# Reciprocal of the softmax sums in four parts, and up-projection results copied out of PSUM half by ScalarE and half by VectorE

### Which function is being tuned?

```python
# x: (2, 4096, 4096); 32 query heads, 8 key/value heads of 128, latent of 32 per head for K and for V
q = (h @ Wq.T).reshape(b, s, 32, 128)
kc = (h @ Wk_down.T).reshape(b, s, 8, 32)
vc = (h @ Wv_down.T).reshape(b, s, 8, 32)
k_cmp, v_cmp = split(concat([kc, vc], -1).reshape(b, s, 512), 2)
k = k_cmp @ Wk_up.T                  # the up-projections
v = v_cmp @ Wv_up.T
attn = softmax(causal(q @ k.T / sqrt(128)))
out = (attn @ v) @ Wo.T
x = x + layernorm(out)
x = x + layernorm(base_and_low_rank_experts(layernorm(x)))
```

### What was edited?

The reciprocal is taken in four parts of 128 columns. A table, INVERSE, made ahead of time, says after which entry each part and the final scaling stand; a step that has a K or V item right behind it is passed over. Each K or V item is copied out of PSUM in two halves of 512 columns, the first by ScalarE (with its own semaphores ka_ev and va_ev), the second by VectorE; TensorE waits for both.

```diff
+def inverse_steps():
+    out, free = {}, 0
+    for e in sorted(HALF_END):
+        j = max(e + LAG + 3, free)
+        for part in range(5):
+            while j + 1 < len(ENT) and ENT[j + 1][0] != "S":
+                j += 1
+            out[j] = (*HALF_END[e], part)
+            j += 1
+        free = j
+    return out
...
         elif kind == "K":
             pe.wait_ge(t.k_ev, a * 4 + b + 1)
+            pe.wait_ge(t.ka_ev, a * 4 + b + 1)
         else:
             pe.wait_ge(t.v_ev, a * 8 + b + 1)
+            pe.wait_ge(t.va_ev, a * 8 + b + 1)
...
     def inverse(m, part):
         v.wait_ge(t.n_mm, m + 1)
         v.drain()
-        op = v.reciprocal(t.RZ[:, part * 256:(part + 1) * 256], bank(t, 7)[:, part * 256:(part + 1) * 256])
-        if part == 1:
+        cols = slice(part * 128, (part + 1) * 128)
+        op = v.reciprocal(t.RZ[:, cols], bank(t, 7)[:, cols])
+        if part == 3:
             op.then_inc(t.n_rd, 1)
...
-                v.tensor_copy(t.KF[a % 2][:, b * 1024:(b + 1) * 1024], t.PS[j % 2][:]).then_inc(t.k_ev, 1)
+                v.tensor_copy(t.KF[a % 2][:, b * 1024 + 512:(b + 1) * 1024], t.PS[j % 2][:, 512:1024]
+                              ).then_inc(t.k_ev, 1)
...
-                v.tensor_copy(t.VF[a % 2][:, b * 1024:(b + 1) * 1024], t.PS[j % 2][:]).then_inc(t.v_ev, 1)
-        if j - LAG - 5 in HALF_END:
-            scale_out(*HALF_END[j - LAG - 5])
-        if j - LAG - 4 in HALF_END:
-            h, half = HALF_END[j - LAG - 4]
-            inverse(2 * h + half, 1)
-        if j - LAG - 3 in HALF_END:
-            h, half = HALF_END[j - LAG - 3]
-            inverse(2 * h + half, 0)
+                v.tensor_copy(t.VF[a % 2][:, b * 1024 + 512:(b + 1) * 1024], t.PS[j % 2][:, 512:1024]
+                              ).then_inc(t.v_ev, 1)
+        if j in INVERSE:
+            h, half, part = INVERSE[j]
+            if part < 4:
+                inverse(2 * h + half, part)
+            else:
+                scale_out(h, half)
...
+    def up_evict(j, a, b):          # ScalarE
+        if ENT[j][0] == "K":
+            s.wait_ge(t.k_mm, a * 4 + b + 1)
+            if a >= 2:
+                s.wait_ge(t.s_mm, (a - 1) * 4 * NU)
+            s.activation(t.KF[a % 2][:, b * 1024:b * 1024 + 512], t.PS[j % 2][:, 0:512], AF.Copy
+                         ).then_inc(t.ka_ev, 1)
...
     for j, ent in enumerate(ENT):
         if ent[0] != "S":
+            up_evict(j, *ent[1:])
             continue
```

More of the change, by code:

```diff
@@ L142, in tensors @@
     t.wup_ld = S("wup_ld")
-    t.k_mm, t.k_ev = S("k_mm"), S("k_ev")
-    t.v_mm, t.v_ev = S("v_mm"), S("v_ev")
+    t.k_mm, t.k_ev, t.ka_ev = S("k_mm"), S("k_ev"), S("ka_ev")
+    t.v_mm, t.v_ev, t.va_ev = S("v_mm"), S("v_ev"), S("va_ev")
     t.s_mm, t.exp_rdy, t.msk_rdy = S("s_mm"), S("exp_rdy"), S("msk_rdy")
@@ L284 @@
             if e[0] == "S" and e[2] in (NU0 - 1, NU - 1)}
+def inverse_steps():
[9 more added lines that the diff above has]
+    return out
+INVERSE = inverse_steps()
 def piece_no(stage, oc, q):
@@ L576, in front @@
             pe.wait_ge(t.k_ev, gk * 4 + max(p.kt for p in UNITS[b]) // 8 + 1)
+            pe.wait_ge(t.ka_ev, gk * 4 + max(p.kt for p in UNITS[b]) // 8 + 1)
             for p in UNITS[b]:
@@ L625, in back @@
         pe.wait_ge(t.v_ev, (gk // 2) * 8 + max(p.kt for p in UNITS[u]) // 4 + 1)
+        pe.wait_ge(t.va_ev, (gk // 2) * 8 + max(p.kt for p in UNITS[u]) // 4 + 1)
         if u == 0:
@@ L966, in scale_out @@
         v.tensor_tensor(t.Q[:, q:q + 512], src, t.RZ[:], AL.mult).then_inc(t.on_rdy, 1)
-    for j in range(len(ENT) + LAG + 6):
+    for j in range(max(INVERSE) + 1):
         if j < len(ENT):
@@ L1184, in scalar_program @@
         s.activation(sd, sd, AF.Sqrt).then_inc(t.sd4_rdy, 1)
+    def up_evict(j, a, b):
[5 more added lines that the diff above has]
+                         ).then_inc(t.ka_ev, 1)
+        else:
+            s.wait_ge(t.v_mm, a * 8 + b + 1)
+            if a >= 2:
+                s.wait_ge(t.z_mm, (a - 1) * 32)
+            s.activation(t.VF[a % 2][:, b * 1024:b * 1024 + 512], t.PS[j % 2][:, 0:512], AF.Copy
+                         ).then_inc(t.va_ev, 1)
     for j, ent in enumerate(ENT):
         if ent[0] != "S":
+            up_evict(j, *ent[1:])
             continue
```

### Where does the old version spend its time?

How to read it: one execution, slowest core, us unless ns; L and a number is a source line. 1 busy time by engine, 2 the same in 40 slices (tenths; PEclk the granted TensorE clock), 3 DMA queues, 4 the chain that set the end, 5 groups by cost and what they waited for, 6 DMA issues and landing times.

```text
span 2610.5 us, 36459 instructions; the slowest of 8 cores (2598.8 to 2610.5 us)
## 1 busy us (share of the span) xinstructions
PE 2376.1 (91%) x13465; PEld 1103.9 (42%) x13465; DVE 1031.7 (40%) x1881; ACT 743.0 (28%) x804; POOL 102.9 (4%) x200
## 2 busy tenths in 40 slices
PE   7999999999988898898899999999993889999992
PEld 3344444444434444444444444444442454444440
DVE  0566666313345666666666630100125610001015
ACT  4100000000006676676677820000025510000023
POOL 2000000000000000000000000000000000000000
PEclk9999999999999999999999999999996889999996
DMA  9889999478900000000003024633359454333339
GB/s 151 133 139 148 143 151 161 73 115 154 166 17 1 1 2 1 1 2 1 1 2 66 2 48 86 106 68 65 65 98 171 109 87 83 69 69 69 69 95 323
DMA packets 35206, 216.24 MB, mean 83 GB/s; under 512 B 5472, under 2 KB 5472, under 8 KB 11616
## 3 DMA queue, kind: packets, MB, share of 16 engines
q0 software_dynamic: 27792, 177.19, 40.7%
q1 hardware_dynamic: 7248, 36.73, 4.3%
HBM read 365.89 MB, written 25.19 MB: 150 GB/s over the span
## 4 chain that ended last, share of the span: by engine, by line
PE 77%; DVE 6%; ACT 6%; DMA 4%; issue 4%; DVEq 3%; POOL 0%; ACTq 0%; POOLq 0%; SPq 0%
PE ps L706 16%; PE ps L484 16%; PE ps L763 15%; PE ps L579 8%; PE ps L547 6%; PE ps L634 6%; ACT P L1195 4%; PE ps L612 2%; PE ps L514 2%; DMA XT<-XTO 2%; DMA XRA<-XOWN 1%; DVEq L957 1%; DVE VF L983 1%; PE ps L588 1%; DMA OUT<-OST 1%
## 5 line engine op out<-in xcount | busy, mean ns | idle before, releaser
L1195 ACT ACTIVATE P<-ps 128x1024 bf16<-128x1024 f32 (+1 forms) x576 | 525.0, 951 | 217.6 <-PE ps L579 206.3
L763 PE MATMUL ps<-W,Q 128*128 128x512 bf16 x2048 | 445.0, 379 | 0.0
L706 PE MATMUL ps<-W,Q 128*128 128x512 bf16 x2048 | 442.8, 379 | 0.0
L484 PE MATMUL ps<-XT,WQ 128*128 128x512 bf16 x1920 | 424.8, 381 | 0.8 <-DVE MROWN L814 0.8
L579 PE MATMUL ps<-Q,KF 128*128 128x512 bf16 (+15 forms) x1536 | 326.2, 315 | 73.4 <-ACT P L1195 25.8
L634 PE MATMUL ps<-P,VF 128*128 128x512 bf16 (+15 forms) x1536 | 325.7, 315 | 2.0 <-DVE VF L983 1.5
L706 PEld LDWEIGHTS ps<-W,Q 128*128 128x128 bf16 x2048 | 200.5, 98 | 241.8 <-issue 0.8
L763 PEld LDWEIGHTS ps<-W,Q 128*128 128x128 bf16 x2048 | 200.1, 98 | 240.9
L484 PEld LDWEIGHTS ps<-XT,WQ 128*128 128x128 bf16 x1920 | 183.0, 98 | 228.3 <-issue 19.0
L958 DVE RECIPROCAL RZ<-ps 128x256 f32<-128x256 f32 x128 | 225.0, 1758 | 62.5 <-PE ps L647 56.1
L579 PEld LDWEIGHTS ps<-Q,KF 128*128 128x128 bf16 x1536 | 115.7, 97 | 239.5 <-issue 184.0
(11 more groups left out here) (125 smaller groups left out, 1492.0 us busy)
## 6 DMA issues: line engine op xcount, KB each, us to landing
W<-WO POOLq DMA_DIRECT2D x32, 1024.0 KB, 9.1
W<-BW POOLq DMA_DIRECT2D x32, 1024.0 KB, 9.8
WQ<-WQ POOLq DMA_DIRECT2D x30, 1024.0 KB, 10.1
XS<-XB POOLq DMA_DIRECT2D x24, 1024.0 KB, 10.8
XR<-XTB POOLq DMA_DIRECT2D x24, 1024.0 KB, 13.0
OUT<-OST SPq DMA_DIRECT2D x16, 1024.0 KB, 7.1
XT<-XTO POOLq DMA_DIRECT2D x16, 512.0 KB, 34.1
X1D<-Y SPq DMA_DIRECT2D x8, 1024.0 KB, 7.8
```

What stands on the lines that cost most here:

```text
L484: mm = pe.matmul(bank(t, b0 + e), t.WQ[hd % 3][:, c * 128:(c + 1) * 128], t.XT[:, c * 1024 + e * 512:c * 1024 + (e + 1) * 512], start=(c = ...
L706: mm = pe.matmul(bank(t, half * 4 + tt), t.Q[:, q + tt * 128:q + (tt + 1) * 128], w[:, (c % 8) * 512:(c % 8 + 1) * 512], start=(c == 0), s ...
L763: mm = pe.matmul(bank(t, half * 4 + tt), t.Q[:, q + tt * 128:q + (tt + 1) * 128], w[:, (c % 8) * 512:(c % 8 + 1) * 512], start=(c == 0), s ...
L1195: s.activation(t.P[n % NPR][:, 0:wid], t.PS[j % 2][:, 0:wid], AF.Exp, scale=SCALE).then_inc(t.exp_rdy, 1)
```

### How long did it take before?

| | before |
|---|---|
| time, median of 3 runs | 2612.56 us (2612.51 to 2613.97) |
| profiled execution, its own time | 2611.55 us |
| span of its slowest core (core 5) | 2610.5 us |
| spans of the 8 cores | 2598.8 to 2610.5 us |
| mean granted TensorE clock, by core | 0.967 to 0.970 |
| TensorE matmul busy, share of span | 2376.1 us, 91% |
| VectorE busy | 1031.7 us, 40% |
| ScalarE busy | 743.0 us, 28% |
| attention, from 767 to 1520 us: TensorE, ScalarE, VectorE busy | 670.88, 526.32, 477.22 us |

### What happened to the run time?

The kernel needs nearly the same time, 0.39% more.

The change made the kernel slower: 2623.83 us median of 7 runs, against 2613.23 us for the kernel before in 7 runs beside it; the ratio is 1.0039, with a 95% interval of 1.0027 to 1.0051. The forecast was 2592 us, between 2580 and 2604 us. (All ratios here leave out the executions in which one die ran at a lower clock, so medians of all runs can stand above what a ratio says, and attention of the kernel with the split copies alone is read on cores 4 to 7, the die that kept its clock.)

What follows compares the result with a forecast made beforehand. TensorE was taken to set attention's pace, other engines costing time only where a PSUM tile is not yet read out; 12 + 8 + 0.5 + 4 + 2 - 6, about 20 us saved, gave 2592 us, range 2580 to 2604.

Steps and rivals of the forecast that it cites:

- 8 us off the waits for K copies: Scores in attention from 780 us on: 15 waits for K copies, 22.4 us in all, each 0.53 us shorter.
- 12 us off those for V copies: Scores in attention from 780 us on: 25 waits for V copies, 14.8 us in all, each 0.5 us shorter.
- 0.5 us off a single one: Product with the values, from 780 us on: its one wait of 1.5 us may lose 0.5 us.
- the 26.5 us of gains in the sum: Attention's gains: 12 us V waits, 8 K waits, 0.5 single wait, 4 items before 780 us, 2 reciprocal placing.
- Six us were set off for exponentials: ScalarE's queue in attention: 64 copies of about 0.6 us delay exponentials when it is behind, costing 6 us.
- The strongest way to a slower time: Attention: ScalarE's copies and the later reciprocal cost 38 us against 26 won, giving 2625 us; slower by over 0.2%: chance 0.05.
- The first, 38 us by these copies: ScalarE's copies land where exponentials already hold TensorE, each adding its whole 0.6 us, 38 us more.
- the later reciprocal holds back the spreading of Z: VectorE's reciprocal in attention ends later and delays the spreading of Z; no size of its own given.
- a gain of 2 us: Keeping reciprocals away from the entry before a K or V item, where long ones hold a copy back, gives 2 us.

Runs made afterwards that it cites:

- the split copies alone: Changed kernel with the reciprocal put back to two halves and TensorE waiting for ScalarE's copies only where the count rises: 0.9916 of the kernel before.
- the thinned kernel: Kernel before, its own repeated waits for K and V copies left out, nothing of the change in it: 2591.41 us, 0.9921 of the kernel before.

### Why was the prediction wrong, and what of it held?

The main cause of the slowdown is none of the moved work. It is 1,152 of the 1,216 waits that the change adds to TensorE's instruction stream, in effect one ahead of the scores of each of the 576 score units and one ahead of its product with the values, for a copy long finished: TensorE had already waited for the same or a higher count, so none of the 1,152 could hold it. With them taken out, and the rest of the change kept, the kernel took 2596.34 us instead of 2623.83 (0.9927 of the kernel before instead of 1.0039), and attention 745.3 instead of 774.2 us, some 5 of these 28.9 us by less time of TensorE at half clock.

**What shorter copies save held, term by term.** The forecast took 8 us off the waits for K copies, 12 us off those for V copies and 0.5 us off a single one, since halves of 0.6 and 0.68 us run beside each other instead of one copy of 1.21 us. From 780 us on, with the split copies alone, these fell by 6.0, 10.3 and 0.5 us, and all waits for copies by 18.8 us. Attention was 25.5 us shorter then (0.9916 of before), near the 26.5 us of gains in the sum, but that is partly luck: about 8.5 us of it came from less time at half clock, for which the forecast had no term.

**What ScalarE takes back was small.** Six us were set off for exponentials held up by ScalarE's 64 copies. TensorE's waits for exponentials rose by 3.6 us, and by 1.5 us with the split alone. The strongest way to a slower time that the forecast named had two parts. The first, 38 us by these copies, did not happen; the second, that the later reciprocal holds back the spreading of Z, did, but it had no price of its own. The time given for that way, 2625 us, was nearly met by another cause.

**The step that failed: the sum had no term for the waits themselves.** It priced what TensorE waits for and put the instructions by which it waits at nothing. Doubling the waits for K and V copies in the kernel before, with nothing else of the change, made attention 36 us longer (1.0142), up to 7 us of it by more time at half clock. In a head without K or V items, where nothing ran at half clock, these 36 waits more cost 0.88 us of 19.43 us; taking the 36 out of the changed kernel gave 0.69 us. That is about 0.02 us for one wait. Six of the head's 18 entries grew by 0.10 or 0.11 us (for instance 1.13 to 1.23 us), three by 0.03 to 0.14 us, and nine by nothing; what hides the waits in those nine was not found out. The profile before gave at most a hint, in a group that the forecast did not read: 184.0 us of idle time before the weight loads of the scores were put down to nothing but the instruction stream. Most of that has other causes, for 162.8 us of it were left when 1,152 waits were taken off the kernel before. That run, with no other edit, took 0.9921 of the time before: its own repeated waits already cost it about 20 us. Whether any other instruction in the stream would cost as much as a wait was not tried.

**The second miss: the four-part reciprocal was counted as a gain of 2 us; it is a loss.** The same 512 columns take 4 x 0.958 = 3.83 us instead of 2 x 1.758 = 3.52 us, spread over four entries instead of two, and the copy of the next half's Z comes between them. The spreading of Z into the bank that is being read then waits: 9.0 us in 18 waits. Alone on the kernel before, the four parts made attention 7.1 us longer (1.0024). The gain that the forecast saw is real and larger than its 2 us, for waits for copies fell by 13 us there, but 16.2 us of waits for the reciprocal came. Without the added waits, they cost 6.8 us between the two kernels with split copies (with about 2 us of clock in either figure). In the head without items they cost 0.76 us alone, and 0.86 us in the changed kernel with few waits.

**The sum, by the runs:** split copies -25.5 us, four parts +6.8 us, added waits +28.9 us; together the 10.2 us measured for attention. These are three steps of one chain of kernels, so they add up by construction; that the parts do not depend on what stands beside them is not shown. By the estimate of 0.5 us per us at half clock, they are -17, +5 and +24 us without the clock. In the head without items and without half clock, the same three steps are +0.10, +0.86 and +0.69 us; together the 1.65 us by which it grew. Where the 0.10 us come from is not shown. The waits cost 36 us on the kernel before and 28.9 us here (29 and 24 without the clock; 0.88 and 0.69 us in the head without items), and taking the four parts out of the finished change gave only 1.2 us; five of eight cores then spent 34.1 us at half clock, which by the same estimate hid about 5 us. The split copies and the thinning of the old waits were not run together.

**The clock.** In the kernel before, TensorE was at 1.2 GHz for 27.3 us of attention on seven cores, mostly in six stretches; in the changed kernel with few waits for 10.2 to 13.7 us. Fewer gaps between groups of matmuls and less time at half clock came together there, and doubled waits on the kernel before brought more of it, 34.1 to 41.0 us. But 1,152 waits fewer on the kernel before brought more of it as well, 34.1 to 37.5 us, so the number of waits does not settle it. The Trainium skill, "TensorE: Matmul & The Clock Gate", section "A second HAM failure mode: psum-queue depth-cycling", describes a kernel whose short idle times between groups of matmuls on cycled PSUM banks made the clock go down and up again. The trace agrees with it in that the clock went down and up again within attention, six times on seven cores of the kernel before; that short idle times were the cause is not shown, and why one core of a kernel fell four times and another eight is not shown by any run here.

### What carries over to other kernels?

Count the instructions of the engine that sets the pace, waits too. Here a wait on a semaphore that was surely past cost TensorE about 0.02 us, in a stream that feeds many short matmuls, and there were over a thousand. So emit one only where the awaited count is higher than the last one waited for on that engine. When a change adds waits, look at a stretch that the change does not otherwise touch, as head 29 here, before and after. And when a long operation is cut into parts, ask who waits for the last part, not only who stood behind the first.

### What did the runs show of the hardware?

- A wait is 51 ns in TensorE's stream by the trace, met or not. A met one cost 0.019 to 0.024 us (0.69, 0.81 and 0.88 us for 36 in one head), and that well before matmul lines show issue waits: the kernel before had 0.4 us there and lost about 20 us of attention to 1,152 of them, although the thinned kernel had more time at half clock (34.1 to 37.5 us against 27.3).
- Two such waits per entry moved six of a head's 18 entries by 0.10 to 0.11 us and three by 0.03 to 0.14 us, while nine did not move; the head took the same time within 0.01 us on all 8 cores.
- A reciprocal of 128 x 128 fp32 out of PSUM took 0.958 us and one of 128 x 256 1.758 us: 0.16 us do not shrink with the columns.
- The same program in one execution fell to half clock for 20.5 us on three cores and for 34.1 us on five, 7 us of attention apart (765.9 to 766.5 us against 773.0 to 773.3). A change of 5 us in such a stage has to be read from a stretch without clock falls.
